# Edge loads in larger rows, and the table rows of a group on 42 partitions in three products

## What was changed

The edge features are loaded for four groups at once (ring of 2 instead of 6 single ones), the broadcast destinations for eight groups at once and to 42 partitions instead of 126, and the 42 table rows on 42 partitions, with the three pieces side by side in 768 bytes. ST has 42 rows; each of the four products of a group with 126 rows becomes three with 42 rows. Group counts are padded to a multiple of four. Outside of the edge stages the table pieces go through four banks instead of two, and a few constants and one memset move.

```diff
-R_EA, R_PB, R_BC, R_Q, R_ST, R_S, R_M, R_PT = 6, 4, 2, 12, 3, 6, 3, 4
+R_EA, R_PB, R_BC, R_Q, R_ST, R_S, R_M, R_PT = 2, 4, 2, 12, 3, 5, 3, 4
+LB = 8
...
+        PBK = [bank[i] for i in (4, 5, 0, 1)]
...
                         for g in range(NG):
-                            if g >= R_EA:
-                                e.wait_ge(v_C, g - R_EA + 1)
-                            e.dma_start(ea[:, g % R_EA, :], a["eaT"][g, :, :]).then_inc(v_ea[g % R_EA], 16)
-                            if g % 4 == 0:
-                                k = g // 4
-                                n = min(4, NG - g)
+                            if g % LQ == 0:
+                                k = g // LQ
+                                if k >= R_EA:
+                                    e.wait_ge(v_C, LQ * (k - R_EA) + LQ)
+                                e.dma_start(ea[:, k % R_EA, :], a["eaT"][k, :, :]).then_inc(v_ea[k % R_EA], 16)
+                            if g % LB == 0:
+                                k = g // LB
+                                n = min(LB, NG - g)
                                 if k >= R_BC:
-                                    e.wait_ge(v_st, 4 * (k - R_BC) + 4)
-                                e.dma_start(bc[0:K, k % R_BC, 0:n * GE], a["dstR"][:, g * GE:(g + n) * GE].broadcast_to([K, n * GE])).then_inc(v_bc[k % R_BC], 16)
+                                    e.wait_ge(v_st, LB * (k - R_BC) + LB)
+                                e.dma_start(bc[0:W, k % R_BC, 0:n * GE], a["dstR"][:, g * GE:(g + n) * GE].broadcast_to([W, n * GE])).then_inc(v_bc[k % R_BC], 16)
                             if g >= R_PB:
                                 e.wait_ge(v_C, g - R_PB + 1)
                             base = e.value_load(baseI[0:1, g:g + 1], min_val=0, max_val=N - 1)
-                            e.dma_start(PB[0:K, g % R_PB, :], tabP[l][bass.ds(base, W), :].rearrange("w (h d) -> (w h) d", d=D)).then_inc(v_pb[g % R_PB], 16)
+                            e.dma_start(PB[0:W, g % R_PB, :], tabP[l][bass.ds(base, W), :]).then_inc(v_pb[g % R_PB], 16)
...
                                 for j in range(J):
-                                    last = e.matmul(bank[i % R_C][:, j * D:(j + 1) * D], ST[0:K, i % R_ST, j * P:(j + 1) * P], PB[0:K, i % R_PB, :], start=False, stop=(j == J - 1))
+                                    for h in range(3):
+                                        last = e.matmul(bank[i % R_C][:, j * D:(j + 1) * D], ST[0:W, i % R_ST, j * P:(j + 1) * P], PB[0:W, i % R_PB, h * D:(h + 1) * D],
+                                                        start=False, stop=(j == J - 1 and h == 2))
```

More of the change, by code:

```diff
@@ L19 @@
 NG = -(-E // GE)
-EP = NG * GE
+LQ = 4
+NQ = -(-NG // LQ)
+NGP = NQ * LQ
+JG = J * LQ
+EP = NGP * GE
 W = 42
-K = 3 * W
 NB = -(-N // P)
@@ L31 @@
 NC = len(CH)
-R_EA, R_PB, R_BC, R_Q, R_ST, R_S, R_M, R_PT = 6, 4, 2, 12, 3, 6, 3, 4
+R_EA, R_PB, R_BC, R_Q, R_ST, R_S, R_M, R_PT = 2, 4, 2, 12, 3, 5, 3, 4
+LB = 8
 R_C = 4
 PF = R_Q - 2
-NBIG = 10240
+NBIG = 12224
 WALL = ("wq0", "wp0", "wc0", "wu0", "w2x", "w2a", "w2u", "wq1", "wp1", "wc1", "mwT", "uwx", "uwa", "uw2")
@@ L66, in build @@
         iotap = sb("iotap", [P, 1])
-        third = sb("third", [P, W - 1])
-        wrow = sb("wrow", [P, 1])
         low = sb("low", [P, P])
@@ L81, in build @@
         AC = sb("AC", [P, 2, NT])
[L82 to L85, removed]
+        srcE = sb("srcE", [P, NGP, J], I32)
+        relE = sb("relE", [P, NGP, J], BF16)
+        dstE = sb("dstE", [P, NGP, J], I32)
+        baseI = sb("baseI", [1, NGP], I32)
         flagI = sb("flagI", [1, 1], I32)
@@ L115, in build @@
         QS, at = carve(0, [NC, 4 * D])
-        basE = QS[:, 0, 0:NG].bitcast(I32)
+        basE = QS[:, 0, 0:NGP].bitcast(I32)
         k3, at = carve(512, [3, 5, D], BF16)
@@ L123, in build @@
         for l in range(2):
-            v = {n: sems(f"{n}{l}_", r) for n, r in (("ea", R_EA), ("pb", R_PB), ("bc", R_BC), ("q", R_Q))}
+            v = {n: sems(f"{n}{l}_", r) for n, r in (("ea", 3), ("pb", R_PB), ("bc", R_BC), ("q", R_Q))}
             v.update((n, sem(f"{n}{l}")) for n in ("C", "st", "s", "cn", "tt", "rl", "A", "ag"))
@@ L148, in node_rows @@
             return t[b * P:(b + n) * P, :].rearrange("(b p) d -> p b d", p=P)
+        PBK = [bank[i] for i in (4, 5, 0, 1)]
         def pieces_tensor(e, l, p_c, p_lo):
             for c, (b, n) in enumerate(CH):
-                if c >= 2:
-                    e.wait_ge(p_lo, c - 1)
-                o = bank[4 + c % 2]
+                if c >= len(PBK):
+                    e.wait_ge(p_lo, c - len(PBK) + 1)
+                o = PBK[c % len(PBK)]
                 e.matmul(o[:, 0:n * D], ones[0:1, :], c4[0:1, l, 0:n * D], start=True, stop=False)
@@ L161, in p_bank @@
             n = CH[c][1]
-            return bank[4 + c % 2][:, 0:n * D].rearrange("p (b d) -> p b d", d=D)
+            return PBK[c % len(PBK)][:, 0:n * D].rearrange("p (b d) -> p b d", d=D)
         def p_piece(c, h):
@@ L233, in _ @@
                 stored(e, s_tabQ[0])
-                e.dma_start(basE, a["base"].broadcast_to([P, NG])).then_inc(s_bas, 16)
+                e.dma_start(basE, a["base"].broadcast_to([P, NGP])).then_inc(s_bas, 16)
                 pieces_sync(e, 0, p0[4])
@@ L269, in _ @@
                 e.memset(low[:, :], 1.0).then_inc(s_id, 1)
-                e.memset(third[:, :], 1.0).then_inc(s_id, 1)
                 e.iota(iotaf[:, :], pattern=[[1, W]], base=0, channel_multiplier=0,
@@ L274, in _ @@
                        allow_small_or_imprecise_dtypes=True).then_inc(s_cst, 1)
-                e.wait_ge(s_id, 3)
+                e.wait_ge(s_id, 2)
                 e.affine_select(out=ident[:, :], in_=ident[:, :], compare_op=ALU.not_equal, fill=1.0, base=0,
@@ L279, in _ @@
                                 pattern=[[-1, P]], channel_multiplier=1).then_inc(s_cst, 1)
-                e.affine_select(out=third[:, :], in_=third[:, :], compare_op=ALU.is_ge, fill=0.0, base=-3,
-                                pattern=[[-3, W - 1]], channel_multiplier=1).then_inc(s_cst, 1)
                 e.wait_ge(s_src, 16)
@@ L293, in link @@
                     e.wait_ge(s_v, cnt[0])
-                e.memset(AC[:, :, :], 0.0)
+                e.memset(AC[:, 0, :], 0.0)
                 for c in range(0, NC, 2):
@@ L307, in _ @@
                 pieces_vector(e, 0, p0[1], p0[2], p0[3], p0[4])
-                e.wait_ge(s_cst, 7)
+                e.wait_ge(s_cst, 6)
                 e.wait_ge(s_dst, 16)
                 e.wait_ge(s_bas, 32)
[L312 to L315, removed]
+                e.tensor_scalar(bank[6][:, 0:NGP], basE, iotap[:, 0:1], None, ALU.add)
+                e.tensor_copy(bank[6][:, NGP:NGP + W], iotaf[:, :])
+                link(e.tensor_tensor(relE[:, :, :], dstE[:, :, :], basE.unsqueeze(2).broadcast_to([P, NGP, J]), ALU.subtract))
                 link(e.memset(stat[:, :], 0.0))
@@ L327, in _ @@
                 e.tensor_reduce(vsum[:, :], vio[:, :], AX, ALU.add).then_inc(s_flag, 1)
+                e.memset(AC[:, 1, :], 0.0)
                 e.wait_ge(s_vt, 1)
@@ L353, in _ @@
                 e.matmul(bank[7][0:1, D:2 * D], ucol, w2T[2], start=True, stop=True).then_inc(s_c0, 1)
-                e.wait_ge(s_cst, 7)
+                e.wait_ge(s_cst, 6)
                 e.wait_ge(s_c1, 1)
+                e.wait_ge(s_qa, NC // 2)
                 pieces_tensor(e, 0, p0[0], p0[4])
@@ L362, in build @@
         at = 0
-        g_ea, at = carve(at, [GE])
+        g_ea, at = carve(at, [LQ * GE])
         g_P, at = carve(at, [3 * D], BF16)
@@ L372, in build @@
         g_k, at = carve(at, [8])
-        g_iD, at = carve(at, [J], I32)
-        g_iS, at = carve(at, [J], I32)
+        g_iD, at = carve(at, [JG], I32)
+        g_iS, at = carve(at, [JG], I32)
         g_iC, at = carve(at, [1], I32)
@@ L398, in general_sync @@
                         zero[:, 0:D + 1].unsqueeze(1).broadcast_to([P, NA // P, D + 1])).then_inc(q["z"], 16)
-            with e.Fori(0, NG) as i:
-                hold(e, l, q["C"], i * J + 1)
+            with e.Fori(0, NQ) as i:
+                hold(e, l, q["C"], i * JG + 1)
                 e.dma_start(g_ea, a["eaT"][bass.ds(i, 1), :, :].rearrange("g p e -> p (g e)")).then_inc(q["ea"], 16)
-            e.wait_ge(q["done"], NG * J + 1)
+            e.wait_ge(q["done"], NQ * JG + 1)
             e.dma_start(g_all, sumD[l][0:NP, :].rearrange("(b p) d -> p b d", p=P)).then_inc(q["all"], 16)
@@ L410, in general_gpsimd @@
             e.sem_inc(q["done"], 1)
-            with e.Fori(0, NG) as i:
+            with e.Fori(0, NQ) as i:
                 hold(e, l, q["idx"], i + 1)
-                for j in range(J):
-                    hold(e, l, q["h"], i * J + (j + 1))
+                for j in range(JG):
+                    hold(e, l, q["h"], i * JG + (j + 1))
                     for tab, to, ix in ((tabP, g_P, g_iD), (tabQ, g_Q, g_iS)):
@@ L417, in general_gpsimd @@
```

(62 more changed lines are left out.)

## The program it belongs to

```python
# layer 0
edge_input = concatenate([x[dst], x[src], edge_attr, u_edge], axis=1)
edge_messages = relu(edge_input @ W1.T + b1)
aggregated = segment_sum(edge_messages, dst, num_segments=x.shape[0])
y = relu(concatenate([x, aggregated, u_expanded], axis=1) @ W2.T + b2)
x = layernorm(x + y)
# layer 1
h = relu(concatenate([x[src], x[dst], edge_attr], axis=-1) @ msg_w1 + msg_b1)
summed = segment_sum(h @ msg_w2 + msg_b2, dst, num_segments=num_nodes)
aggregated = where(counts > 0, summed / maximum(counts, 1.0), 0)
updated = relu(concatenate([x, aggregated], axis=-1) @ upd_w1 + upd_b1) @ upd_w2 + upd_b2
x = layernorm(x + updated)
```

## Baseline

| what | before |
|---|---|
| median of 3 runs (lowest, highest) | 5117.44 us (5117.12, 5123.38) |
| profiled execution, its time / span | 5119.45 us / 5117.7 us |
| TensorE busy, share of the span | 3569.4 us, 70% |
| GpSimd busy | 2977.8 us, 58% |
| VectorE busy | 1628.0 us, 32% |
| mean granted clock of TensorE, share of full speed | 0.512 |
| DMA moved | 568.68 MB, mean 111 GB/s |

### Profiler output for the unedited kernel

The page is one execution under the profiler, slowest core; times in us unless marked ns, Lnnn a source line. Parts: engine busy times, 40 slices in busy tenths (PEclk is TensorE's granted clock), DMA queues, the critical chain, the costliest instruction groups (busy, mean ns, idle before and its releaser), DMA issues. The chain is left out here.

```text
span 5117.7 us, 55186 instructions
## 1 busy us (share of the span) xinstructions
PE 3569.4 (70%) x16906; PEld 3300.4 (64%) x16906; DVE 1628.0 (32%) x3964; ACT 590.8 (12%) x1005; POOL 2977.8 (58%) x3156
## 2 busy tenths in 40 slices
PE   4667777777767777777846667676667776676677
PEld 3666666666666666666736666666666666666664
DVE  2333333333333333333423333333332222222223
ACT  1001110111110111111311101111101111111112
POOL 3566666666666666666046666666666666666651
PEclk5555555555555555555755555555555555555556
DMA  4434433443433344444234334444343443444431
GB/s 135 138 110 113 117 114 110 114 121 112 117 111 111 112 113 117 115 114 118 61 92 114 113 112 112 113 119 114 112 115 114 113 116 109 114 114 116 112 111 36
DMA packets 384687, 568.68 MB, mean 111 GB/s; under 512 B 176164, under 2 KB 208271, under 8 KB 384264
## 3 DMA queue, kind: packets, MB, share of 16 engines
q1 hardware_dynamic: 283430, 357.34, 22.7%
q0 software_dynamic: 100096, 205.20, 16.1%
q10 hardware_dynamic: 866, 2.56, 0.1%
HBM read 545.33 MB, written 19.45 MB: 110 GB/s over the span
## 5 line engine op out<-in xcount | busy, mean ns | idle before, releaser
L199 POOL DMA_INDIRECT Qr<-tabQ,srcE x3128 | 2956.9, 945 | 2019.7 <-issue 1004.8
L602 PE MATMUL bank<-wall,BIG 128*128 128x128 f32 x6256 | 1714.6, 436 | 607.4 <-issue 573.3
L602 PEld LDWEIGHTS bank<-wall,BIG 128*128 128x128 f32 x6256 | 1465.0, 328 | 700.1 <-issue 673.3
L615 PE MATMUL bank<-BIG 128*128 128x42 f32 x6256 | 1520.2, 400 | 446.5 <-issue 440.5
L615 PEld LDWEIGHTS bank<-BIG 128*128 128x128 f32 x6256 | 1475.7, 328 | 425.6 <-issue 421.9
L576 DVE TENSOR_TENSOR BIG<-bank,Qr 128x512 f32<-128x512 f32 x782 | 535.8, 685 | 1765.4 <-remote 1564.6
L546 ACT ACTIVATE BIG<-BIG 128x512 f32<-128x512 f32 x782 | 492.4, 630 | 4236.8 <-DVE BIG L576 3358.1
L606 PE MATMUL bank<-BIG 126*128 126x128 bf16 x3128 | 493.2, 312 | 271.5 <-DVE BIG L559 211.8
L587 DVE TENSOR_TENSOR AC<-AC,bank 128x84 f32 (+1 forms) x782 | 169.4, 217 | 1437.5 <-remote 1242.7
L606 PEld LDWEIGHTS bank<-BIG 126*128 126x128 bf16 x3128 | 367.8, 145 | 391.0 <-DVE BIG L559 277.7
L559 DVE TENSOR_TENSOR BIG<-bank,BIG 126x512 bf16<-126x512 f32 x782 | 534.1, 683 | 16.6 <-issue 11.0
(11 more groups left out here) (93 smaller groups left out, 489.9 us busy)
## 6 DMA issues: line engine op xcount, KB each, us to landing
BIG<-in_eaT SPq DMA_DIRECT2D x782, 256.0 KB
BIG<-in_dstR SPq DMA_DIRECT2D x194, 504.0 KB
Qr<-tabQ,srcE POOLq DMA_INDIRECT x3128
BIG<-tabP SPq DMA_DIRECT2D x782, 31.5 KB
tabP<-BIG SPq DMA_DIRECT2D x24, 384.0 KB
tabQ<-BIG SPq DMA_DIRECT2D x24, 256.0 KB, 2.6
X<-in_xN SPq DMA_DIRECT2D x1, 3136.0 KB, 10.7
out<-BIG SPq DMA_DIRECT2D x12, 256.0 KB, 2.3
```

The lines of the kernel that those rows point to most:

```text
L199: e.indirect_dma_start(Q[:, g % R_Q, j, :], None, tabQ[l][:, :], bass.IndirectOffsetOnAxis(ap=srcE[:, g, j:j + 1], axis=0)).then_inc(es[l] ...
L602: e.matmul(bank[i % R_C][:, j * D:(j + 1) * D], ea[:, i % R_EA, j * P:(j + 1) * P], wc[l], start=(j == 0), stop=False)
L615: last = e.matmul(bank[4 + g % 2][:, 0:W], M[:, g % R_M, j, :], S[:, g % R_S, j, :], start=(j == 0), stop=(j == J - 1))
```

## Expected

It took a fast and slow cycle in the edge stages as the bound: 782 groups x (5.28 us dense TensorE + 0.5 us loss) + 386 us outside = 4906 us. It predicted 4900 us, 8 in 10 between 4400 and 5500.

## Timing with the edit

New time over old: 1.0073, so slower.

The kernel became a little slower: 5159.62 us (median of 9 runs, 5145.28 to 5169.37) against 5120.98 us (median of 10 runs of the kernel before), a ratio of 1.0073 with a 95% interval of 1.0061 to 1.0086. I had predicted 4900 us.

The account below looks back on a forecast made before the run.

Parts of the forecast that it names:

- the price of the products on TensorE: Edge stages: eight added bf16 products lengthen TensorE's dense group by 1.26 us, from 4.02 to 5.28 us.
- the loads get lighter: Edge stages: two thirds of broadcast bytes and table packets, and most of SyncE's issues, go.
- the step that put both on the path: Edge group time: TensorE's dense time plus a loss, 5.28 + 0.5 us after the change, over 782 groups.
- loss in slow parts: Edge stages: about 2.03 us a group lost, expected to fall to about 0.5 us; called the weak term.
- the DMA engines nearly idle: Slow part, 1520 to 1524 us: DMA share 0.37 while TensorE is busy 1.46 of 4 us.
- the load burst before a slow part: Edge stage, 1504 to 1508 us: loads at DMA share 0.84 precede the slow part; such bursts get lighter.
- The rival: Edge stages: gathers or instruction count cause slow parts; half or all loss stays, 5297 or 6100 us; slower 0.37.
- a floor that is near: Edge stages: GpSimd needs 4 x (0.945 + 0.30) = 5.0 us for a group's gathers, below the dense 5.28 us.

## Afterwards

### Why the prediction was wrong

**The main cause.** The time of an edge group, 6.05 us before and 6.12 after, is set by the full stream of four gathers a group that GpSimd issues, and the change leaves the gathers as they are. With two gathers a group instead of four the kernel before took 3537 us instead of 5134, and its group was TensorE's dense 4.02 us, with all the loads still made. With all four, but rows of 64 bytes instead of 512, it took 5126 us: the number of gathers (or of their rows, which was the same) counts, not their bytes. Without most gathers the kernel after the change took 4398 us, at TensorE's dense 5.17 us a group, instead of 5160. The gathers alone take up to 4 x (0.945 + 0.30) = 4.98 us of a group; the rest is GpSimd's wait for a place in its ring of twelve groups, 1.16 us a group (1.27 after the change). TensorE's dense group (a group's time where TensorE works without gaps), 4.02 us before and 5.17 after, and the loads lie beside that.

**Near, and partly by luck: the price of the products on TensorE.** The prediction let eight more products lengthen the dense group by 1.26 us; it grew by 1.15. But with the new loads and only four products it was 4.32 us already, so 0.30 us came without any added product, and the eight added ones cost 0.85. Two errors nearly made up for each other. **Right in direction: the loads get lighter.** 283,430 packets of the load queue became 111,406. Not "most" of SyncE's loads went, though: 1,760 became 1,076.

**Wrong: the step that put both on the path.** The prediction built a group as TensorE's dense time plus a loss in slow parts (stretches in which TensorE creeps, with gaps between its products), held the loss for a consequence of the load bursts, and let it fall from 2.03 to 0.5 us with the lighter loads. The loss is no term of its own. It is what remains of a group that the gathers have set: 6.05 - 4.02 = 2.03 us before, 6.12 - 5.17 = 0.95 after. It did fall by half, but because TensorE filled it, and the group stayed as long; 782 x (5.17 + 0.95) + 386 = 5172 us, near the 5160 measured. That these lie inside the predicted 4400 to 5500 us is owed to the width of the range and not to its reasons. With the new loads and only four products a group, the kernel took 5100 us, 0.5% less than before (ratio 0.9934 to 0.9966). That is all that the loads bring.

The small loss of the whole change comes from the products: with the new loads, twelve of them instead of four took the kernel from 5100 to 5160 us. Of the 0.85 us that they add to the dense group, some 0.08 us a group reach the end (60/782), with GpSimd's ring wait at 1.17 us a group with four and 1.27 with twelve. Whether it is their time or their number that costs this is not shown: with the old loads, tripled products took 5168 us, 0.9% more (1.0065 to 1.012), although TensorE's granted clock rose to 0.66 and it was busy no longer than before.

**Two readings that led there.** The prediction called the DMA engines nearly idle in the slow part, at a share of 0.37; the mean of the stage is 0.40. And it took the load burst before a slow part for its origin. The order also runs the other way: SyncE's loads wait until products free the rings, so a burst follows the end of a slow part. In the kernel before, VectorE went on at 1525.45 us after one, SyncE issued five loads from 1526.32 to 1528.94, and the DMA share was 0.79 from 1528 to 1532.

**The rival was half right.** The prediction's case for a slower kernel had the gathers as one possible origin of the slow parts, and the loads without a part in it. But it kept the loss as an addition to the longer TensorE group, and so came to 5297 or 6100 us. With the gathers as the pace there is nothing to add, and the answer would have been "about the same".

**What the trace had shown.** In the prediction GpSimd's 5.0 us a group were "a floor that is near". A hint that it was more lay at the end of the stage. After the last gather of the first layer, issued at 2448.26 us before and 2454.36 us after, loads and products go on for the last groups. Windows soon after it, while the loads go on, of the kernel before and of the one after (columns: us, then PE, PEld, DVE, ACT and POOL busy with instructions, granted clock, DMA share, GB/s):

```profile
2455.00:2470.00 15.00, 15.00 (x79) 14.75 (x80) 8.55 (x21) 2.52 (x4) 0.00 (x0) 0.50 0.45 130
```

```profile
2455.00:2480.00 25.00, 25.00 (x142) 22.89 (x142) 11.31 (x28) 3.78 (x6) 0.30 (x1) 0.50 0.37 108
```

TensorE is busy the whole time, without a slow part, while the DMA still moves 130 and 108 GB/s. The stretches are about as long as one cycle of fast and slow part, so this alone proves little; but it lies in the kernel before, and it points to the gathers and not to the loads, as the runs then did.

**What stays open.** How the full stream of gathers makes TensorE's results come late, and with them the 1.16 us of ring wait, was not settled. In the kernel after the change a product block ended by its record at 1684.41 us, and VectorE could read it at 1692.03, some 2.6 us after GpSimd's last gather in that run of gathers. With half of the gathers, and GpSimd pausing in each group, VectorE read 0.05 us after the record's end. So the delay is tied to long unbroken runs of gathers; by which path was not tried. No run took the loads away and left all gathers, so it is not shown whether loads of some kind are needed beside the gathers for a slow part. Nor was it tried whether a shorter ring, or fewer and larger gathers, shortens the group.

TensorE's 85% busy after the change, and the slow-looking stretches of its records, are no sign of a limit here. The Trainium skill says in "Perfetto Trace Analysis", section "Summary: the profiler window per engine type", that the end reported for a TensorE instruction is an estimate; the trace is in line with that, since the read followed the recorded end by 0.05 us in one run and by 7.62 us in another.

### What to carry to other kernels

Before a sum is made of one engine's dense time and of "losses", ask whether the loss is only what remains of a period that another engine sets. Neither busy shares nor sums answer that: GpSimd set the pace at 58% busy by the page, with TensorE at 70%, and an engine's work and waits fill every period whether it sets it or not. A run that takes away part of one engine's work answers it at once: here two gathers a group instead of four, 3537 us instead of 5134. The tail of a stage, where one stream has ended and the others go on, gives a hint without any run. And an engine that has slack behind such a pace takes more work nearly free, which is no gain either: here 0.85 us more of products a group cost some 0.08 us, and 2.5 times fewer load packets brought half a per cent.

### What the runs showed of the hardware

- A gather of 128 rows cost the same pace with 64 bytes a row as with 512 (5125.8 and 5133.81 us).
- TensorE's granted clock did not follow its busy share. Without most gathers the kernel before had TensorE busy 700 of 700 us at a clock of 1.00 in its first edge stage (200 to 900 us) and, after a stretch from 960 to 1140 us in which TensorE was busy only 113.70 of 180 us, 1196.71 of 1200 us at 0.50 in its second. That is why it came out at 2788 instead of the 3530 us expected. The kernel after the change without most gathers stayed at 0.50 with TensorE busy 1170 of 1170 us. With the products tripled in the kernel before the clock went back and forth between both levels (mean 0.66, with TensorE busy 817.64 of 1170 us).
- The late results that were looked at were TensorE's. In the kernel after the change, with gathers under way, VectorE began on a product block 1.30 us after the end of its record (1679.24 to 1680.54), while ScalarE followed VectorE's start on that block by 0.72 us (1681.26), as it does with half of the gathers (704.18 to 704.90).
